# A graph network kernel: half of the destination-row gathers moved to the node phase, bias products merged, VectorE's step reordered

### Which function is being tuned?

```python
def _L0_gnn_ref(feature, src, dst, W, b, gamma, beta):
    agg_h = jax.ops.segment_sum(feature[src], dst, num_segments=n_nodes)
    h = jnp.einsum('nd,od->no', agg_h, W) + b
    mu = jnp.mean(h, axis=-1, keepdims=True)
    var = jnp.mean(jnp.square(h - mu), axis=-1, keepdims=True)
    h = (h - mu) * jax.lax.rsqrt(var + LN_EPS)
    return h * gamma + beta
...
def _L1_gnn_ref(...):
    ...
    h = jax.nn.silu(emb @ mlp_w0 + mlp_b0)
    h = jax.nn.silu(h @ mlp_w1 + mlp_b1)
    w = (h @ mlp_w2 + mlp_b2).reshape(-1, 4, MUL)
...
edge_index = jnp.stack([src, dst])
x = _layernorm(x + _L0_gnn_ref(x, src, dst, ...), axis=-1)
x = _layernorm(x + _L1_gnn_ref(x, edge_attr_3, edge_weight, src, dst, 50000, ...), axis=-1)
x = _layernorm(x + _L2_gnn_ref(x, edge_index, ...), axis=-1)
x = _layernorm(x + _L3_gnn_ref(x, edge_index, edge_attr_64, ...), axis=-1)
```

### Which lines change?

Three parts. (1) The node phase has 98 groups, twice the 49 of an edge stage, so each node group `g` gathers one tile of destination rows (`node_early`, GpSimd) and SyncE stores it to a table `dst_x` in HBM (`early_store`); node groups 2k and 2k+1 bring tiles 0 and 1 of edge group k. In `s0` those two tiles come by one plain DMA (`early_load`), and GpSimd gathers tiles 2 and 3 only. (2) `rows_and_bias`, used for the first layer's product and for the second layer's radial weights, adds the bias by one product over all four tiles instead of one per tile. (3) In VectorE's step of `s0`, `rows_to_write` is called after `carry` and `aggregate` instead of first.

```diff
--- before.py
+++ after.py
@@ -53,6 +53,9 @@
 SKIP = 1 << 20
 LAST_ROW = NODES_PAD - 1
 BN = 6
+
+EARLY = NODE_GROUPS // EDGE_GROUPS
+assert EARLY == U and EARLY * EDGE_GROUPS == NODE_GROUPS
 SCALED = 31
 SUMS = (G, 2 * G, G, G)
 
@@ -125,6 +128,8 @@
 
         same_run, same_run_mean = (table(n, (EDGE_GROUPS, P, GP)) for n in ("same_run", "same_run_mean"))
         goes_on_line = nc.dram_tensor("goes_on_line", (1, EDGES_PAD), BF16, kind="Internal").ap()
+
+        dst_x = table("dst_x", (EDGE_GROUPS, P, EARLY * D))
         radial_w = table("radial_w", (EDGE_GROUPS, P, G * D))
         emb_lines = table("emb_lines", (NB, EDGES_PAD))
         gate_line, count_line = (table(n, (1, EDGES_PAD)) for n in ("gate_line", "count_line"))
@@ -283,6 +288,8 @@
         mv = [pair(f"mv{n}_", [P, G, 2]) for n in range(NORMS)]
         vv = [pair(f"vv{n}_", [P, 2, G]) for n in range(NORMS)]
         rstd = [pair(f"rstd{n}_", [P, 2, G]) for n in range(NORMS)]
+        early = pair("early", [P, D])
+        early_idx = pair("early_idx", [P, 1], I32)
         cols = pair("cols", [P, 2 * G], I32)
         mask = pair("mask", [P, G, D], BF16)
         bV = pair("bV", [P, G, D])
@@ -423,14 +430,14 @@
         pad = signals_by_buffer("w_st*16", E)
         nd = signals("y0 st1 mv1 var1 rs1 v_rstd ratio x1 x2 tr xt f_mm gelu rows_mm fg_mm sq2 mv2 rs2 xb y st3 mv3 var3 rs3 x3 "
                                        "tr3 xt3 r_mm z_mm n_mm r_tanh z_tanh hn rh n ya yb tr4 sq4 mv4 rs4 x", N)
-        ndd = signals_by_buffer("x_in*16 x1_st*16 x2_st*16 x3_st*16 x_st*16", N)
+        ndd = signals_by_buffer("x_in*16 x1_st*16 x2_st*16 x3_st*16 x_st*16 early_idx_in=cols_in*16 early_in*16 early_st=dst_in*16", N)
         seg = [signals(f"agg sums*{SUMS[k]}" + (" dcol mid scat" if k in (0, 3) else "") + (" S Sm" if k == 0 else ""), E)
                for k in range(4)]
         segd = [signals_by_buffer(f"idx_in*16 mask_in*16 src_in*{16 * G}"
                                   + (f" scattered*{16 * G} cols_in*16" if k in (0, 3) else "")
                                   + (" dst_in*16 S_st*32" if k == 0 else " S_in=dst_in*16"), E) for k in range(4)]
         s0 = signals("weighted=m0b logit=m1 nw1=ni*3 nw2=a2*3 cinv h_mm sq2 fg mv1 var1 rs1 xb y st2 mv2 var2 rs2 shift x", E)
-        s0d = signals_by_buffer(f"xd_in*{16 * G} x_st*16 attr_in*16", E)
+        s0d = signals_by_buffer(f"xd_in*{16 * (G - EARLY)} early_in=x_in*16 x_st*16 attr_in*16", E)
         s1 = signals("redirect=gelu tr xt up rh m0b m1 vr vr01 vr012 m2 h_mm y st1 mv1 var1 rs1 shift x", E)
         s1d = signals_by_buffer("w_in*16 x_in*16 x_st*16", E)
         s2 = signals("tr xt l_mm r_mm gelu rows_mm fg_mm sq2 mv1 rs1 xb y st2 mv2 var2 rs2 ends=trs shift x", E)
@@ -464,7 +471,7 @@
             eng.wait_ge(*su["t_mask_st"](32))
 
         def node_phase_done(eng):
-            for q in (ndd["x1_st"], ndd["x2_st"], ndd["x3_st"], ndd["x_st"]):
+            for q in (ndd["x1_st"], ndd["x2_st"], ndd["x3_st"], ndd["x_st"], ndd["early_st"]):
                 all_of(eng, q, N)
 
         def slots_done(eng, k):
@@ -533,7 +540,7 @@
                 def stage(g, u, use):
                     reuse_dma(sp, segd[k]["src_in"], u, use, 16 * G, stand=True)
                     if k == 0:
-                        reuse_dma(sp, s0d["xd_in"], u, use, 16 * G, stand=True)
+                        reuse_dma(sp, s0d["xd_in"], u, use, 16 * (G - EARLY), stand=True)
                     if k in (0, 1):
                         sp.dma_start(idx[u][:, :], A["edge_idx"][g]).then_inc(segd[k]["idx_in"][u].sem, 16)
                     else:
@@ -562,12 +569,22 @@
                     sp.dma_start(node_rows(table_, g), flat(buf[u])).then_inc(done[u].sem, 16)
                 return stage
 
+            def early_idx_load(g, u, use):
+                reuse_dma(sp, ndd["early_in"], u, use)
+                sp.dma_start(early_idx[u][:, :], ends_all[:, use, G + u:G + u + 1]).then_inc(ndd["early_idx_in"][u].sem, 16)
+
+            def early_store(g, u, use):
+                sp.wait_ge(*ndd["early_in"][u](16 * (use + 1)))
+                sp.dma_start(dst_x[use][:, u * D:(u + 1) * D], early[u][:, :]).then_inc(ndd["early_st"][u].sem, 16)
+
             def node_step(at):
                 at(-2, unless_first(node_load))
                 at(2, node_store(nd["x3"], x3_table, bF, ndd["x3_st"]))
                 at(4, node_store(nd["x"], out, bO, ndd["x_st"]))
                 at(0, node_store(nd["x1"], x1_table, bW, ndd["x1_st"]))
                 at(0, node_store(nd["x2"], x2_table, bD, ndd["x2_st"]))
+                at(1, early_store)
+                at(-1, early_idx_load)
 
             pipeline(sp, node_step, NODE_GROUPS, 4, -2)
             node_phase_done(sp)
@@ -617,6 +634,10 @@
             def attr_rows_load(g, u, use):
                 reuse(sp, s0["logit"], g)
                 sp.dma_start(attr_rows[u][:, :, :], A["attr"][edges_of(g), :].rearrange("(j p) k -> p j k", p=P)).then_inc(s0d["attr_in"][u].sem, 16)
+
+            def early_load(g, u, use):
+                reuse(sp, s0["xb"], g, stand=True)
+                sp.dma_start(bC[u][:, 0:EARLY, :].rearrange("p j d -> p (j d)"), dst_x[g]).then_inc(s0d["early_in"][u].sem, 16)
 
             def emb_load(g, u, use):
                 if u:
@@ -637,6 +658,7 @@
                 at(-1, cols_load(0))
                 at(-1, dst_load)
                 at(0, mask_load(0))
+                at(0, early_load)
                 at(0, S_store)
                 at(3, radial_store)
                 at(3, x1_slots_store)
@@ -790,12 +812,21 @@
                 reuse(pool, nd["y"], g)
                 pool.tensor_tensor(bE[u][:, :, :], bD[u][:, :, :], over_tiles(half_beta2), ALU.add).then_inc(nd["xb"].sem, 1)
 
+            def node_early(g, u, use):
+                apart(pool, *ndd["early_idx_in"][u](16 * (use + 1)))
+                reuse_dma(pool, ndd["early_st"], u, use, stand=True)
+                pool.indirect_dma_start(
+                    out=early[u][:, :], out_offset=None, in_=x0_table,
+                    in_offset=bass.IndirectOffsetOnAxis(ap=early_idx[u][:, 0:1].bitcast(U32), axis=0),
+                ).then_inc(ndd["early_in"][u].sem, 16)
+
             def node_step(at):
                 at(1, node_xb)
                 at(-1, node_y0)
                 at(0, node_rs1)
                 at(4, power(3, nd, 4, of_squares, nd["mv4"]))
                 at(2, rsqrt(2, nd, 3, 1.0, LN_EPS / 4.0))
+                at(0, node_early)
                 at(1, power(1, nd, 2, of_squares, nd["mv2"]))
 
             pipeline(pool, node_step, NODE_GROUPS, 4, -1)
@@ -821,8 +852,7 @@
             def gather_dst(table_, free, done, tiles=range(G)):
 
                 def stage(g, u, use):
-                    if tiles[0] == 0:
-                        reuse(pool, free, g, stand=True)
+                    reuse(pool, free, g, stand=True)
                     gather(table_, bC, G, done, u, tiles)
                 return stage
 
@@ -842,7 +872,7 @@
 
             def s0_step(at):
                 at(0, gather_src(0, x0_table, seg[0]["agg"]))
-                at(0, gather_dst(x0_table, s0["xb"], s0d["xd_in"]))
+                at(0, gather_dst(x0_table, s0["xb"], s0d["xd_in"], range(EARLY, G)))
                 at(3, scatter(0, x1_table, bW, s0["x"]))
 
             pipeline(pool, s0_step, EDGE_GROUPS, 3)
@@ -1240,9 +1270,9 @@
                 rows_and_bias(ps[u][3], hid1[:, :].rearrange("p (j d) -> p j d", j=G), m2[u][:, :], 2).then_inc(pa["w_mm"].sem, 1)
 
             def rows_and_bias(target, source_t, weights, n):
+                pe.matmul(target[:, :, :], ones3[:, :], bias3[:, n, :].unsqueeze(1).broadcast_to((3, G, D)), start=True, stop=False)
                 for j in range(G):
-                    pe.matmul(target[:, j, :], source_t[:, j, :], weights, start=True, stop=False)
-                    last = pe.matmul(target[:, j, :], ones3[:, :], bias3[:, n, :], start=False, stop=True)
+                    last = pe.matmul(target[:, j, :], source_t[:, j, :], weights, start=False, stop=j == G - 1)
                 return last
 
             def s0_h(g, u, use):
@@ -1760,7 +1790,8 @@
                 dve.tensor_reduce(gates[:, tiles_of(g)], attr_rows[u][:, :, :], mybir.AxisListType.X, ALU.add).then_inc(s0["logit"].sem, 1)
 
             def s0_xb(g, u, use):
-                dve.wait_ge(*s0d["xd_in"][u](16 * G * (use + 1)))
+                dve.wait_ge(*s0d["xd_in"][u](16 * (G - EARLY) * (use + 1)))
+                dve.wait_ge(*s0d["early_in"][u](16 * (use + 1)))
                 reuse(dve, s0["y"], g)
                 dve.tensor_tensor(bD[u][:, :, :], bC[u][:, :, :], over_tiles(rows["beta0"]), ALU.add).then_inc(s0["xb"].sem, 1)
 
@@ -1811,7 +1842,6 @@
                 return stage
 
             def s0_step(at):
-                at(2, rows_to_write(0))
                 at(2, one_over(0, s0, 1))
                 at(3, one_over(1, s0, 2))
                 at(3, shift(1, s0, 2))
```

(1 more changed line is left out.)

### What did one profiled run look like?

The page is one execution under the profiler, slowest core; times in us unless marked ns, Lnnn a source line. Parts: engine busy times, 40 slices in busy tenths (PEclk is TensorE's granted clock), DMA queues, the critical chain, the costliest instruction groups (busy, mean ns, idle before and its releaser), DMA issues. The chain is left out here.

```text
span 3260.4 us, 64925 instructions
## 1 busy us (share of the span) xinstructions
PE 2645.5 (81%) x13412; PEld 1816.2 (56%) x13412; DVE 2419.8 (74%) x9774; ACT 1618.0 (50%) x3588; POOL 2446.2 (75%) x2712
## 2 busy tenths in 40 slices
PE   4999999999977777777775777677775999999996
PEld 2666666666654444444444666655553665656553
DVE  6999999999966666666665989857775666666664
ACT  2888888888853333333332333334443444444443
POOL 7888888888857777777776777578885676777774
PEclk9999999999985555555557999989997999999998
DMA  4444444444435555555545777656664333333331
GB/s 106 146 146 146 146 146 146 146 146 146 144 107 144 145 150 150 153 146 154 155 136 143 198 195 197 170 148 168 171 163 109 80 77 87 85 88 90 85 93 37
DMA packets 426228, 438.92 MB, mean 135 GB/s; under 512 B 124620, under 2 KB 282305, under 8 KB 426176
## 3 DMA queue, kind: packets, MB, share of 16 engines
q1 hardware_dynamic: 379325, 354.03, 35.3%
q0 software_dynamic: 43968, 83.05, 10.3%
q10 hardware_dynamic: 2882, 1.28, 0.2%
HBM read 237.28 MB, written 208.53 MB: 137 GB/s over the span
## 5 line engine op out<-in xcount | busy, mean ns | idle before, releaser
L806 POOL DMA_INDIRECT bA<-x_table,idx x392 | 379.5, 968 | 134.3 <-issue 109.0
L1749 DVE SCALAR_TENSOR_TENSOR sums<-mask,sums,ps 128x128 f32<-128x128 bf16 x980 | 309.5, 345 | 162.7 <-PE ps L1218 146.8
L958 ACT ACTIVATE square<-ps 128x512 f32<-128x512 f32 x294 | 177.5, 604 | 414.5 <-PE ps L1245 293.9
L763 POOL TENSOR_TENSOR rstd<-mv,neg_half 128x4 f32<-128x4 f32 x245 | 249.8, 1020 | 114.1 <-DVE mv L1597 114.1
L1244 PE MATMUL ps<-w_center,sums 128*128 128x128 f32 x392 | 153.8, 495 | 191.7 <-DVE sums L1749 191.6
L837 POOL DMA_INDIRECT out<-bF,scat x196 | 196.1, 1000 | 142.0 <-ACT bF L949 97.2
L806 POOL DMA_INDIRECT bW<-x_table,idx x196 | 198.0, 1010 | 91.1 <-issue 46.3
L755 POOL TENSOR_TENSOR rstd<-vv,neg_half 128x4 f32<-128x4 f32 x245 | 250.2, 1021 | 20.4
L1043 ACT COPY xt<-ps 128x512 f32<-128x512 f32 x196 | 113.8, 581 | 303.5 <-PE ps L1113 271.0
L1597 DVE TENSOR_REDUCE mv<-square 128x4 f32<-128x516 f32 (+1 forms) x294 | 198.2, 674 | 81.9 <-ACT square L958 81.9
L837 POOL DMA_INDIRECT x_table<-bW,scat x196 | 202.0, 1031 | 73.5 <-issue 58.8
(11 more groups left out here) (320 smaller groups left out, 7954.1 us busy)
## 6 DMA issues: line engine op xcount, KB each, us to landing
x_table<-bF SPq DMA_DIRECT2D x196, 256.0 KB, 2.0
x_table<-bW SPq DMA_DIRECT2D x98, 264.0 KB, 2.3
bA<-in_x SPq DMA_DIRECT2D x98, 256.0 KB
x_table<-bD SPq DMA_DIRECT2D x98, 256.0 KB, 2.4
out<-bO SPq DMA_DIRECT2D x98, 256.0 KB
mask<-goes_on_line SPq DMA_DIRECT2D x196, 128.0 KB
bS<-same_run SPq DMA_DIRECT2D x98, 256.0 KB
bC<-x_table SPq DMA_DIRECT2D x98, 256.0 KB
```

The source lines that it names most:

```text
L763: pool.tensor_tensor(rstd[n][u][:, 0, :], values(n, u), neg_half[:, 0:G], ALU.pow).then_inc(s[f"rs{m}"].sem, 1)
L806: pool.indirect_dma_start(out=buf[u][:, j, :], out_offset=None, in_=table_, in_offset=bass.IndirectOffsetOnAxis(ap=idx[u][:, col + j:col + ...
L958: act.activation(target[u][:, :, 0:D], ps[u][source][:, :, :], ACT.Square, scale=scale).then_inc(done.sem, 1)
L1749: dve.scalar_tensor_tensor(sums[h][u][:, j, :], mask[u][:, j, :], before, ps[u][b][:, j, :], ALU.mult, ALU.add).then_inc(s["sums"].sem, 1)
```

### What were the times without the change?

| what | before |
|---|---|
| time, median of 3 runs | 3261.78 us (3260.35 to 3262.21) |
| profiled execution: its time, its span | 3262.21 us, 3260.4 us |
| PE / PEld busy | 2645.5 us (81%) / 1816.2 us (56%) |
| DVE busy | 2419.8 us (74%) |
| ACT busy | 1618.0 us (50%) |
| POOL busy | 2446.2 us (75%) |
| granted TensorE clock over the span | 0.862 |

### Did it help?

New time over old: 0.9724, so faster.

| | before | after |
|---|---|---|
| time, median | 3261.8 us (3260.4 to 3262.2) | 3172.0 us (3169.5 to 3175.3) |
| profiled span | 3260.4 us | 3167.8 us |
| granted TensorE clock over the span | 0.862 | 0.891 |

The ratio is 0.9724, with a 95% interval of 0.9712 to 0.9736: about 90 us faster, where 80 were forecast. The profiled execution of the kernel after took 3169.55 us, 2.5 less than the median, so differences read from the two profiles come to 92.6 us.

The account below looks back on a forecast made before the run. GpSimd's queue was taken to bound the first edge stage and, after the change, the node phase: 3262 - 117 (122 off, less 5 for imperfect following) + 37 = 3182 us, range 3150 to 3225 us, chance 0.93 for faster.

Parts of the forecast that it names:

- GpSimd sets the first edge stage: First edge stage: GpSimd's queue sets the pace; two of twelve DMAs fewer, 15.32 to 12.82 us a group, 122 us off.
- imperfect following: First edge stage: 5 us allowed against the 122 us off, leaving -117 us.
- The other engines keep the new pace because their busy time is below it: First edge stage: TensorE's 11.4 and VectorE's 9.8 us busy a group lie below GpSimd's new 12.82 us.
- VectorE's wait for the scatter holds up TensorE's next product: First edge stage: rows to write after the carry keep VectorE from delaying TensorE while a scatter lands; no separate gain.
- not as gains of their own: First edge stage: merged bias and later rows to write only let other engines keep GpSimd's pace; no time of their own.
- The node phase pays 0.38 us a group: Node phase: the 1.25 us gather fills GpSimd's 0.87 us idle; period 9.09 to 9.47 us, +37 us over 98 groups.
- The strongest counter-case: Node phase: 0.87 us is loop latency, +122 us; TensorE's lower clock limits edge gain to -59 us; 3325 us; slower: 0.05.

### Why was the prediction nearly right, and which step missed?

The kernel went from 3261.8 to 3172.0 us, and 3182 were forecast. The main cause of the 90 us is GpSimd's queue in the first edge stage. Two of its twelve indirect DMAs a group are gone, the group went from 15.32 to 12.77 us, and the destination gathers, from the first to the last, take 609.9 us instead of 731.2 (-121.3). Against it stand 37 us in the node phase, which got the gathers, and 10 us more came from the end of the first edge stage.

**GpSimd sets the first edge stage: right, with a condition.** The prediction took 2 x 1.25 us off each of 49 groups, 122 us, less 5 us for imperfect following. The gathers' stretch gave 121.3, so the 5 us were hardly needed. The pace before is GpSimd's alone: with the other two parts made and all twelve DMAs left, that stretch stayed at 733.9 us and the kernel took 3251.8 us beside 3259.6.

**The other engines keep the new pace because their busy time is below it: this reason missed.** The prediction read 11.4 us of TensorE and 9.8 of VectorE a group as fitting into 12.8, and named the two small parts of the change together as what lets the engines keep up. Busy time was not the test. With the early rows alone the kernel took 3228.7 us, only 1% faster than before, though TensorE was busy just 328.7 of 400 us, 11.2 a group. With the rows to write later and the bias still split, TensorE was busier, 345.6 of 400 us, and the group took 12.8 us. A loop of waits held the early rows alone at 13.7 us a group: late TensorE product, ScalarE's hidden values, the edge rows that ScalarE writes after them, the scatter, VectorE's wait for its landing at the head of its step, the sums, and TensorE again. One link of it the prediction had named and had right: VectorE's wait for the scatter holds up TensorE's next product. What it had not seen is that ScalarE carries the delay back to GpSimd. For the pace the two parts are alternatives rather than both needed (stretch: first to last gather of destination rows; tail: from there to the second edge stage's first load; clock: granted to TensorE between 1100 and 1500 us):

| bias merged | rows to write later | time | ratio to before | stretch | tail | clock |
|---|---|---|---|---|---|---|
| no | no | 3228.7 us | 0.9903 | 657.3 us | 55.3 us | 0.53 |
| yes | no | 3175.2 us | 0.9739 | 607.1 us | 51.8 us | 0.67 |
| no | yes | 3183.1 us | 0.9752 | 616.8 us | 46.1 us | 0.54 |
| yes | yes | 3172.0 us | 0.9724 | 609.9 us | 43.5 us | 0.58 |

All four fetch rows early. Either part gives back 46 to 54 us; the second one on top gives 3 to 11, at the edge of what the intervals part. Of the 47.4 us by which the first row's stretch exceeds the last's, 43.0 are idle time of GpSimd before scatters (102.0 us against 59.0). The later rows to write take VectorE's wait out from in front of the sums, and they alone restored the pace with the clock unchanged. The merged bias makes TensorE's stretch shorter, and by more than the bias products. At the lower clock level (1.2 GHz, a granted clock of 0.50) four tiles with a bias each took 3.75 us, from 1203.85 to 1207.60:

```profile
1203.85 0.79 PE L1274 MATMUL ps<-w_center,sums 128*128 128x128 f32 x2 [4.07 <-DVE sums L1779]
1204.57 0.28 PE L1275 MATMUL ps<-bias,ones 3*128 3x128 bf16 x1
1204.78 0.80 PE L1274 MATMUL ps<-w_center,sums 128*128 128x128 f32 x2
...
1207.60 0.80 PE L1274 MATMUL ps<-m,hid 128*128 128x128 f32 x2
```

In the kernel after, the same four tiles with one bias product took 2.39 us at a granted clock of 0.54 and, in the second set, 2.54 us at 0.50:

```profile
1310.98 0.45 PE L1273 MATMUL ps<-bias,ones 3*128 3x512 bf16 x1 [3.50 <-DVE sums L1779]
1311.36 2.08 PE L1275 MATMUL ps<-w_center,sums 128*128 128x128 f32 x8
1313.37 0.60 PE L1273 MATMUL ps<-bias,ones 3*128 3x512 bf16 x1
1313.90 2.08 PE L1275 MATMUL ps<-m,hid 128*128 128x128 f32 x8
```

A group has two such sets, so TensorE saves about 2.5 us a group. The clock that it was granted was higher too with the merged bias alone (0.67 against 0.53), and no run parts the shorter products from the higher clock.

The loop was tested at two of its links. One is VectorE's order, the third row of the table. The other is ScalarE's: with the early rows alone and ScalarE writing the edge rows before the hidden values, the time fell from 3228.7 to 3202.2 us and GpSimd's waits for those rows from 31.6 to 4.6 us in 400. The link is shown, but it is not the whole loss. Of the 30 us that this kernel is slower than the whole change, 11.1 are its longer tail, 10.9 are idle time of GpSimd before scatters and 8.1 are longer bars of its indirect DMAs. TensorE then waited 37.7 us for the hidden values in the 400; no run shows how much of the remainder that costs.

**The two small parts "not as gains of their own": missed, by about 10 us.** At the end of the stage no gather is left to issue, and the length is set by the pipeline that drains. The four kernels with the later rows to write need 42.6 to 46.1 us from the last destination gather to the second edge stage's first load; the four without it (the one before among them) need 51.8 to 55.3 us. So these 10 us go with the later rows to write. They and 4 of the 5 us that had been allowed for imperfect following are why the gain was 90 us and not 80. With all gathers left in the edge stage the two small parts brought 7.8 us by themselves.

**The node phase pays 0.38 us a group: right.** The prediction set the gather's 1.25 us against the 0.87 us for which GpSimd stood idle and got +37 us. GpSimd's wait of 0.9 us is gone there, and it sets the period as forecast. Without the gathers in the node phase the kernel took 3135.3 us, 37 less. The size was a little low, and its close match is in part luck. Over all 98 groups the period went from 8.99 to 9.41 us, 0.42 a group and 40.5 us at the last one; the instruction behind the new gather took 1.11 us instead of 1.01. The first destination gather of the first edge stage came only 36.7 us later, since the passage to it took 51.2 us instead of 55.0, for which no run shows a reason. The strongest counter-case, in which the idle time is the latency of a loop and the full 1.25 us is added, would have cost 122 us there; it did not come, for 40.5 us were added.

One thing that the sum rests on is how a GpSimd bar is to be read. With the early rows alone, the last scatter of a group ended its bar at 1223.63 us, but VectorE, waiting for it to land, went on only at 1225.68 (its wait is put down to that scatter's landing). The Trainium skill says the same in "Perfetto Trace Analysis", section "DMA Instruction — SWDGE (GPSIMD)": the profiler's end of such an instruction is the end of descriptor generation, not of the data's movement. The trace agrees, with 2.05 us between the two. So the queue's pace is bars and gaps, and the landing time belongs to the waits of other engines.

What stays open: how the loss of the early rows alone divides among the links of the loop ahead of GpSimd's idle time, and why GpSimd's bars are 8.1 us longer with ScalarE's other order. From the second edge stage's first load to the end the profiled run took 2.3 us more, less than the 5.8 us between the fastest and the slowest run of the kernel after.

### What carries over to other kernels?

When one engine's queue paces a stage with nothing but issue gaps, moving instructions from it into idle time of an earlier phase pays its start-to-start time, less what exceeds the idle time there. Before counting on the new pace, do not compare it with the others' busy times alone: follow one turn of the loop through the engines' fixed orders, and look for a wait that stands in front of work that others need. A stage in VectorE's or ScalarE's step that waits for something late belongs behind the work that does not need it: in VectorE's step that brought 46 us. It has to be tried, for the same kind of move in ScalarE's step brought 27 us and let TensorE wait for the hidden values instead.

### What did the runs show of the hardware?

A short bf16 product of 3 rows between fp32 products cost TensorE more than its own length. At the lower clock level each fp32 tile took 0.72 us to the start of its bias product (1203.85 to 1204.57), but 0.50 us in an unbroken row (2.01 us for four), and the bias products 0.21 us each; one product over all four tiles took 0.38 to 0.53 us. In the stretch with the bias product per tile and in the second set with one product the granted clock was 0.50; there four tiles took 3.75 and 2.54 us. The rows of weight loads around it, with the early rows alone and then after the change:

```profile
1204.57 0.10 PEld L1275 LDWEIGHTS ps<-bias,ones 3*128 3x128 bf16 x1 [0.23 <-issue]
1204.78 0.50 PEld L1274 LDWEIGHTS ps<-w_center,sums 128*128 128x128 f32 x2
```

```profile
1311.36 1.78 PEld L1275 LDWEIGHTS ps<-w_center,sums 128*128 128x128 f32 x8 [0.29 <-issue]
```

The loads of an fp32 tile (0.50 us) are longer than the bias product ahead of them (0.28 us), so that product cannot cover them, while an unbroken row of fp32 products can cover the next loads. That reading fits the numbers, but no run tested it by itself.
